# The shared feed-forward of two transformer layers, on 64-row and 64-column halves of TensorE

### Which function is being tuned?

```python
# layer 0 (hidden 1024), layer 1 (hidden 768)
h = h + _L0_attn_ref(_layernorm(h), ...)
z = jax.nn.silu(xf @ sw1.T) * (xf @ sw3.T) @ sw2.T            # layer 0, shared
return (y + z).reshape(Bb, Ss, D)                             # y: the two experts of each token
...
shared = jax.nn.silu(x @ ws_gate) * (x @ ws_up) @ ws_down     # layer 1, shared
alpha = jax.nn.sigmoid(x @ sg_w + sg_b)
return alpha * shared + (1.0 - alpha) * routed
```

### What does the change do?

Gate and up: the 192 features are cut into three parts of 64. The inputs lie twice, on partitions 0 to 63 and 64 to 127, with the parts in another order in the lower half, and the gate weights lie on the upper 64 partitions, the up weights on the lower ones. Each step issues the gate product on rows 0 to 63 and the up product on rows 64 to 127. Down: the weights become the stationary side in blocks of 64 columns, and image 0 of the group goes to the first 64 columns of the array, image 1 to the other 64, so the sums of a group come out turned (features by tokens) in one bank. Once a group, ScalarE copies them out and twelve transposes turn them back. The second layer norm of each layer now writes 64 of its columns twice, its output is transposed in three steps an image half instead of two, the router sums three products of 64 rows instead of two of 96, and the bias of layer 1's gate goes into the exponential instead of an extra row.

```diff
 def shared_up(i, job):
-    for w, bank in ((0, job % 2), (1, 2 + job % 2)):
-        n = 0
-        for k in range(2):
-            at = k * c.shared + q * 128
-            high, low = (x[:, at:at + 128] for x in split[w])
-            for l, r in ((low, XTh), (high, XTh), (high, XTl)):
-                x_ = mm(ps[:, bank, 0:2 * N], l, r[:, k, 2 * two * N:2 * (two + 1) * N], n == 0, n == 5)
-                n += 1
+    high, low = split
+    n = 0
+    for k in range(3):
+        at = k * c.shared + q * 128
+        for l, r in ((low, XTh), (high, XTh), (high, XTl)):
+            for w in range(2):
+                half_ = slice(DH * w, DH * w + DH)
+                x_ = mm(ps[:, 2 * w + job % 2, 0:2 * N], l[half_, at:at + 128], r[half_, k, 2 * two * N:2 * (two + 1) * N], n == 0, n == 8)
+            n += 1
     x_.then_inc(m.gu_full, 1)
...
 def down(job):
-    if q == 0 and two:
-        pe.wait_ge(m.d_used, 4 * two)
-    for t in range(4):
-        x_ = mm(ps[0:P, 4 + t // 2, (t % 2) * D:(t % 2 + 1) * D], gT[:, job % 4, t * P:(t + 1) * P], wd[:, q, :],
-                q == 0 and t % 2 == 0, q == c.sch - 1)
-        if q == c.sch - 1 and t == 1:
-            x_.then_inc(m.d_full, 1)
+    if q == 0 and two >= 2:
+        pe.wait_ge(m.d_used, 4 * (two - 1))
+    for n in range(3):
+        for w in range(2):
+            x_ = mm(ps[DH * w:DH * w + DH, 4 + two % 2, n * N:(n + 1) * N], wd[:, q, n * DH:(n + 1) * DH], gT[:, job % 4, w * N:(w + 1) * N],
+                    q == 0 and n == 0, q == c.sch - 1)
     x_.then_inc(m.gT_used, 1)
+
+def turn_sums(two, w, at_end):
+    pe.wait_ge(m.d_copied, two + 1)
+    if w:
+        pe.wait_ge(m.d_used, 4 * two + (0 if at_end else 2))
+    half_ = slice(DH * w, DH * w + DH)
+    for s in range(2):
+        for n in range(3):
+            x_ = nc.tensor.transpose(ps[0:P, sums_bank(two, w), s * D + n * DH:s * D + (n + 1) * DH],
+                                     turned_sums[two % 2][half_, n, s * P:(s + 1) * P], ident[half_, half_])
+    x_.then_inc(m.d_full, 1)
...
     for job in range(first + 2, end):
...
         down(job - 2)
+        two, q = divmod(job, c.sch)
+        if two not in (0, BEFORE) and q in (2, 3):
+            turn_sums(two - 1, q - 2, False)
...
     down(end - 2)
     down(end - 1)
+    for w in range(2):
+        turn_sums(end // c.sch - 1, w, True)
...
 # ScalarE, in the loop over jobs and at its end
+def copy_sums(two):
+    act.wait_ge(m.gT_used, c.sch * (two + 1))
+    nc.scalar.copy(turned_sums[two % 2], ps[:, 4 + two % 2, 0:3 * N].rearrange("p (k n) -> p k n", k=3)).then_inc(m.d_copied, 1)
...
 # VectorE: the sums of a group in two calls, at jobs 2 and 3 of the next group instead of both at job 1
-    if q == 1 and two not in (0, BEFORE):
-        add(i, two - 1)
+    if q in (2, 3) and two not in (0, BEFORE):
+        add(i, two - 1, q - 2)
...
 # VectorE, second layer norm of each image
     for s in range(2):
-        nc.vector.tensor_scalar(xn2[:, s, :], rows(2 * b + s), mv2[:, s, 0:1], rstd2[:, s:s + 1],
-                                ALU.subtract, ALU.mult).then_inc(m.xn2, 1)
+        for at, w in ((D, DH), (0, D)):
+            x_ = nc.vector.tensor_scalar(xn2[:, s, at:at + w], rows(2 * b + s, w), mv2[:, s, 0:1], rstd2[:, s:s + 1],
+                                         ALU.subtract, ALU.mult)
+        x_.then_inc(m.xn2, 1)
...
 # TensorE, its transposes (both layers) and the router
-        for k in range(2):
-            t_ = nc.tensor.transpose(ps[0:KC, ONE, k * N + s * P:k * N + (s + 1) * P],
-                                     xn2[:, s, k * KC:(k + 1) * KC], ident[0:P, 0:P])
+        for k in range(3):
+            t_ = nc.tensor.transpose(ps[:, ONE, k * N + s * P:k * N + (s + 1) * P],
+                                     xn2[:, s, k * DH:k * DH + 128], ident[0:P, 0:P])
...
-        mm(o_, xT2[0:KC, 0, s * P:(s + 1) * P], wr[0:KC, 0, 0:c.ew], True, False)
-        x_ = mm(o_, xT2[:, 1, s * P:(s + 1) * P], wr[:, 1, 0:c.ew], False, True)
+        for k in range(3):
+            x_ = mm(ps[0:P, ONE, s * c.ew:(s + 1) * c.ew], xT2[0:DH, k, s * P:(s + 1) * P], wr[:, k, 0:c.ew], k == 0, k == 2)
```

More of the change, by code:

```diff
@@ L92 @@
 ROW_PARTS = ((0, 80), (80, P))
-ATT_LOADS = (9, 8)
+ATT_LOADS = (8, 7)
 BEFORE = 2
@@ L114 @@
 HW = P + N
-MADE = 17
+MADE = 16
 def count(entries):
@@ L189, in build @@
         rstd2 = sb("rstd2", [P, 2])
-        xn2 = sb("xn2", [P, 2, D])
-        xT2 = sb("xT2", [KC + 1, 2, N])
+        xn2 = sb("xn2", [P, 2, 256])
+        xT2 = sb("xT2", [128, 3, N])
         qT = sb("qT", [128, HEADS, N])
@@ L211, in build @@
         LG = sb("LG", [P, T, 17])
-        split = [[sb(f"w_{w}_{part}", [KC, 2 * 1024], F32R) for part in ("high", "low")] for w in ("gate", "up")]
+        split = [sb(f"w_{part}", [128, 3 * 1024], F32R) for part in ("high", "low")]
+        turned_sums = [OT[:, 0:3, :], OT[:, 3:6, :]]
         wd = sb("wd", [128, 8, D])
@@ L216, in build @@
         gT = sb("gT", [128, 4, 2 * N])
-        w13_whole = [sb(f"w13_{i}", [128, 2, 2, 512]) for i in range(2)]
+        w13_both = sb("w13_both", [128, 2, 2, 2, 512])
+        w13_whole = [w13_both[:, i, :, :, :] for i in range(2)]
         w13 = [[[x[0:KC, w, :, :].rearrange("p k n -> p (k n)")[:, 0:2 * c.hidden].rearrange("p (k n) -> p k n", k=2) for w in range(2)]
                 for x in w13_whole] for c in L]
-        whole = [x[0:KC, :, :, :].rearrange("p w k n -> p (w k n)") for x in w13_whole]
+        whole = w13_both[:, :, :, :, :].rearrange("p u w k n -> p (u w k n)")
         w2 = [sb(f"w2_{i}", [128, 4, D]) for i in range(2)]
@@ L304, in build, with sums_bank @@
         gathered = [sem(f"gathered{n}") for n in range(2)]
+        def sums_bank(two, w):
+            return 4 + (two + (w if two in (BEFORE - 1, 3) else 0)) % 2
         def layer_signals(i):
@@ L367, in layer_signals @@
             m.d_full = sem(f"d_full_L{i}")
+            m.d_copied = sem(f"d_copied_L{i}")
             m.d_used = sem(f"d_used_L{i}")
@@ L428, in load_shared @@
                 c, m = L[i], S[i]
-                for dst, name in ((whole[0][:, 0:2 * c.shared], "wg"), (whole[1][:, 0:2 * c.shared], "wu")):
-                    sp.dma_start(dst, a[f"{name}{i}"].rearrange("p k n -> p (k n)")).then_inc(m.ld_shared, 16)
+                sp.dma_start(whole[:, 0:3 * c.shared], a[f"wgu{i}"].rearrange("p k n -> p (k n)")).then_inc(m.ld_shared, 16)
                 sp.dma_start(wd[:, 0:c.sch, :], a[f"wd{i}"]).then_inc(m.ld_shared, 16)
@@ L856, in route @@
                     for s in range(2):
-                        o_ = ps[0:P, PS_K, s * c.ew:(s + 1) * c.ew]
-                        mm(o_, xT2[0:KC, 0, s * P:(s + 1) * P], wr[0:KC, 0, 0:c.ew], True, False)
-                        x_ = mm(o_, xT2[:, 1, s * P:(s + 1) * P], wr[:, 1, 0:c.ew], False, True)
+                        for k in range(3):
+                            x_ = mm(ps[0:P, PS_K, s * c.ew:(s + 1) * c.ew], xT2[0:DH, k, s * P:(s + 1) * P], wr[:, k, 0:c.ew], k == 0, k == 2)
                     x_.then_inc(m.router, 1)
@@ L1090, in copy_xT2 @@
                         act.wait_ge(m.xT_saved, b)
-                    nc.scalar.copy(xT2[0:KC, :, :], ps[0:KC, ONE, 0:2 * N].rearrange("p (k n) -> p k n", k=2)).then_inc(m.xT2, 1)
+                    nc.scalar.copy(xT2[:, :, :], ps[:, ONE, 0:3 * N].rearrange("p (k n) -> p k n", k=3)).then_inc(m.xT2, 1)
                 def copy_logits(b):
@@ L1158, in copy_xT2 @@
                         act.wait_ge(m.xT_saved, b)
-                    nc.scalar.copy(xT2[0:KC, :, :], ps[0:KC, PS_X, 0:2 * N].rearrange("p (k n) -> p k n", k=2)).then_inc(m.xT2, 1)
+                    nc.scalar.copy(xT2[:, :, :], ps[:, PS_X, 0:3 * N].rearrange("p (k n) -> p k n", k=3)).then_inc(m.xT2, 1)
                 def copy_k(b):
@@ L1204, in shared @@
             def shared(i, half_):
[L1205 to L1208, removed]
+                c, m = L[i], S[i]
+                def copy_sums(two):
+                    act.wait_ge(m.gT_used, c.sch * (two + 1))
+                    nc.scalar.copy(turned_sums[two % 2], ps[:, 4 + two % 2, 0:3 * N].rearrange("p (k n) -> p k n", k=3)).then_inc(m.d_copied, 1)
+                before = BEFORE * c.sch
+                for job in range(before, c.s_jobs) if half_ else range(4, before):
+                    shared_silu(i, job, job % 2)
+                    two, q = divmod(job, c.sch)
+                    if q == 1 and two not in (0, BEFORE):
+                        copy_sums(two - 1)
+                copy_sums(3 if half_ else BEFORE - 1)
             def experts(i):
@@ L1283, in _ @@
             nc.vector.memset(eps2[:, :], EPS).then_inc(const_made, 1)
-            for t_ in (xT, xT2):
-                nc.vector.memset(t_[KC:KC + 1, :, :], 1.0).then_inc(const_made, 1)
+            nc.vector.memset(xT[KC:KC + 1, :, :], 1.0).then_inc(const_made, 1)
             n_img = 6 * 128 * NP
@@ L1495, in attention0, with rows @@
                 c, m = L[0], S[0]
-                def rows(t):
```

(57 more changed lines are left out.)

39 lines of the change are left out of this document (21 added, 18 removed).

### What did one profiled run look like?

How to read it: one execution, slowest core, us unless ns; L and a number is a source line. 1 busy time by engine, 2 the same in 40 slices (tenths; PEclk the granted TensorE clock), 3 DMA queues, 4 the chain that set the end, 5 groups by cost and what they waited for, 6 DMA issues and landing times.

```text
span 833.0 us, 18813 instructions
## 1 busy us (share of the span) xinstructions
PE 758.6 (91%) x6962; PEld 671.4 (81%) x6962; DVE 408.8 (49%) x979; ACT 264.7 (32%) x796; POOL 212.5 (26%) x369
## 2 busy tenths in 40 slices
PE   2888998779999999999998899999999889889898
PEld 1777777658989999999996677777877789888797
DVE  6466787556811111111455675767657348222144
ACT  2124433324312222222112454453544423133311
POOL 1011322321023444442000111222012210388600
PEclk9799999999999999999999999999999799999999
DMA  7400000003218999994403000000000001377561
GB/s 201 114 2 2 8 8 14 8 7 130 77 53 246 273 274 265 270 270 145 82 1 86 1 8 2 8 8 8 3 7 8 7 7 30 96 212 215 177 123 33
DMA packets 37712, 72.59 MB, mean 87 GB/s; under 512 B 6018, under 2 KB 25391, under 8 KB 37328
## 3 DMA queue, kind: packets, MB, share of 16 engines
q1 hardware_dynamic: 25936, 46.91, 20.6%
q10 hardware_dynamic: 6720, 14.55, 6.1%
q0 software_dynamic: 4992, 10.23, 4.3%
HBM read 63.54 MB, written 8.13 MB: 86 GB/s over the span
## 4 chain that ended last, share of the span: by engine, by line
PE 72%; DVE 13%; issue 5%; DMA 4%; ACT 3%; POOL 2%; POOLq 0%; ACTq 0%; DVEq 0%
PE ps L507 68%; DVE hg L1553 3%; DMA xs<-normal_rows,from_row 3%; DVE ET L1525 2%; PE ps L605 2%; PE ps L977 1%; DVE top L1391 1%; ACT Ex L1076 1%; DVE V L1385 1%; DVE xn L1365 1%; POOL xs L1914 1%; DVE qT L1378 1%; PE ps L552 1%; DVE xn L1548 1%; DMA w<-in_xp 1%
## 5 line engine op out<-in xcount | busy, mean ns | idle before, releaser
L507 PE MATMUL ps<-xsT,w 96*128 96x128 f32 (+1 forms) x1280 | 151.5, 275 | 0.0
L507 PEld LDWEIGHTS ps<-xsT,w 96*128 96x128 f32 (+1 forms) x1280 | 146.3, 184 | 0.2
L1829 DVE TENSOR_TENSOR hg<-sg,ps 128x512 f32<-128x512 f32 (+1 forms) x52 | 29.3, 563 | 168.0 <-PE ps L507 147.5
L1948 POOL TENSOR_TENSOR ve<-mv,eps 82x2 f32<-82x2 f32 x32 | 7.7, 241 | 313.7 <-DVE mv L1427 138.7
L507 PE MATMUL ps<-wd,gT 128*82 128x192 f32 x448 | 82.5, 331 | 0.5 <-ACT LG L1142 0.3
L507 PE MATMUL ps<-xT,wqk 64*128 64x164 f32 (+2 forms) x768 | 77.5, 311 | 4.8 <-DVE V L1385 2.1
L507 PEld LDWEIGHTS ps<-xT,wqk 64*128 64x128 f32 (+2 forms) x768 | 71.0, 193 | 12.2 <-issue 10.8
L1914 POOL DMA_INDIRECT xs<-normal_rows,from_row x52 | 50.9, 979 | 89.2 <-DVE from_row L1845 80.2
L507 PEld LDWEIGHTS ps<-wd,gT 128*82 128x82 f32 x448 | 68.5, 154 | 5.2 <-ACT LG L1142 0.4
L1076 ACT ACTIVATE Ex<-ps,nb 82x82 f32<-82x82 f32 (+1 forms) x192 | 65.9, 358 | 1.2 <-DVE nb L1395 1.1
L1202 ACT ACTIVATE sg<-ps 128x328 f32<-128x328 f32 x56 | 24.6, 443 | 126.2 <-PE ps L507 126.2
(11 more groups left out here) (209 smaller groups left out, 1350.6 us busy)
## 6 DMA issues: line engine op xcount, KB each, us to landing
w<-in_we_gate SPq DMA_DIRECT2D x28, 384.0 KB, 4.6
w<-in_we_up SPq DMA_DIRECT2D x28, 384.0 KB, 4.8
w<-in_we_down ACTq DMA_DIRECT2D x28, 384.0 KB, 4.0
w<-in_we_gate SPq DMA_DIRECT2D x24, 144.0 KB, 2.6
w<-in_we_up SPq DMA_DIRECT2D x24, 144.0 KB
w<-in_we_down ACTq DMA_DIRECT2D x24, 144.0 KB
normal_rows<-xn SPq DMA_DIRECT2D x16, 120.0 KB
XN<-expert_out SPq DMA_DIRECT2D x4, 480.0 KB
```

The source lines that it names most:

```text
L507: return nc.tensor.matmul(o, l, r, start=start, stop=stop, skip_group_check=True)
L1829: nc.vector.tensor_tensor(hg[u][0:c.mc, 0:c.nch, :], sg[u][0:c.mc, 0:w].rearrange("p (c n) -> p c n", c=c.nch), ps[0:c.mc, 3 + u, 0:w].rea ...
```

### How fast was the old version?

| what | us |
|---|---|
| time, median of 3 runs (833.82 to 838.44) | 837.64 |
| the profiled execution's own time | 834.96 |
| its span | 833.0 |
| TensorE busy in the span | 758.6 (91%) |
| VectorE busy | 408.8 (49%) |
| ScalarE busy | 264.7 (32%) |
| GpSimd busy | 212.5 (26%) |
| layer 0, first two groups (with the routing): from, to | 196 to 241 |
| layer 0, last two groups (with the combining): from, to | 390 to 437 |
| layer 1, first two groups: from, to | 677 to 711 |
| layer 1, last two groups: from, to | 791 to 829 |

### What was predicted before the run?

TensorE was taken to bound the four shared feed-forward stretches. Of 42 us saved, 6 for routing, 9 for ends, 4 for transposes inside and 6 for images were taken off: about 17 us gained, to 820 us, range 806 to 832.

### Faster or slower?

The edit cost 0.78% of the run time.

The changed kernel takes 844.16 us (median, 836.16 to 849.46) against 838.04 us before in the same runs; the ratio is 1.0078 with a 95% interval of 1.0051 to 1.0106. It is slower by 0.8%, where 820 us was forecast.

The account below looks back on a forecast made before the run.

Parts of the forecast that it names:

- the images' work: Each image: about 0.5 us more of transposes, router products and normalisation, entered as 6 us lost in the sum.
- the jobs' saving: Shared feed-forward, 56 jobs: gate and up save 0.45 us a job, down 0.3, at most 42 us.
- halves run side by side: Gate and up: 64-row products of 328 columns in one pass overlap, 0.15 us a pair, 1.35 us a job.
- The strongest way to the other side: Gate and up: one-pass half-row products do not overlap, 0.9 us more a job, ending near 875 us; slower given 0.07.
- VectorE's routing holds the first groups back: First halves of the shared stages: routing is one long chain on VectorE, so 6 us of the saving is lost.
- 2 to 2.5 us more at each of four ends: Each of four ends: a copy, twelve transposes and two additions in series, 9 us lost in all.
- The 19 us expected of these stages: First halves, beside the routing: 19 us of saving expected there, about a third of it lost.

### Why was the prediction wrong?

The kernel was forecast to fall from 838 to 820 us and rose to 844 us, by 0.8% (interval 0.5 to 1.1%). The main cause has two parts. First, the second norm, transposes and router products that the change adds to each image lie on its serial chain, and put alone on the kernel before they cost 15.8 us (853.4 us, ratio 1.0189): more than the 14.4 us that the shared part gave in its four stages in the profiled executions. Second, TensorE's granted clock fell from 0.975 to 0.958 on average, which by the spread of the executions of each kernel is worth about 12 us. The first part is shown by an experiment; the second is an estimate, seen in the traces only at places, and it overlaps the first, since the extra work alone already lowered the clock to 0.969.

Three things failed by some 10 us each: two terms of the forecast's sum, the images' work (6 us, measured 15.8 alone) and the jobs' saving (42 us, measured 32), and the clock, which had no term (about 12 us by the estimate).

**That halves run side by side: right.** Gate and up on 64 rows start as pairs every 0.15 us, and twelve down records on 64 columns hold TensorE 0.99 us where 0.95 to 1.0 was forecast. The strongest way to the other side, that half-row products would not overlap, did not happen.

**A job's saving of 0.75 us, 42 us over 56 jobs: mis-sized, 0.57 us, 32 us.** The down product was to save 0.3 us and saves 0.18, because the rows before were misread: the eight old records held 1.17 us, not 1.3. The difference was a delay of 0.13 us of the first gate product behind them (0.28 us between starts instead of 0.15), and with pairs it is still there (0.25). Gate and up were to save 0.45 us and save 0.39, because from the last pair to the down records it is now 0.24 us where it was 0.15. With the old down product put back between the 64-row pairs, the down records held 1.46 us instead of 1.17, and the job 3.00 us against 3.10 of before: without the turned down product nearly the whole saving would have been lost. The Trainium skill, "TensorEngine Tiling (Array Packing)", Key Properties, says that changing the tiling mode drains TensorE; the trace agrees, with 0.09 us more ahead of the old down records between the pairs and 0.29 us more behind them.

**That VectorE's routing holds the first groups back, 6 us: the size came out, the reason only in part.** The 20 jobs of these two stages would give 11.4 us at 0.57, and the stages gave 5.5. But TensorE waited for the routing only 0.92 us in layer 0 and 2.02 in layer 1, where it had not waited before. The rest went to the transposes, the ends and, in layer 0, a clock of 0.58 from 202 to 206 us. So half of the agreement is luck. (The 19 us expected of these stages fit neither their 20 jobs at 0.75 us, 15 us, nor all 28 jobs of the first groups, 21 us.)

**2 to 2.5 us more at each of four ends, 9 us: wrong in kind.** From the last silu product to the last addition the four ends take 4.47, 4.48, 5.80 and 4.29 us, before 4.04, 4.49, 5.25 and 4.24: the shorter down products nearly pay for the copy and the transposes. The price came after the end. The copy and the additions leave TensorE pauses of 0.67 and 1.07 us, a third of 1.42 us follows, and the clock falls to near 0.5 for the first expert tile: 4.2 us more in layer 0 and 4.6 in layer 1, of which 2.1 came back in the rest of layer 1's experts. So the total was near the forecast for another reason, which is luck. With idle products in the pauses the clock stayed at 1.00 and the time from the first row fetch to the first expert product fell from 13.1 and 11.3 us to 9.8 and 6.6. In the total this gained 4.7 us where most of the images' extra work was taken off as well, and none that shows on the changed kernel as it is. In that kernel's trace 2.2 us were lost again to waits for rows in layer 1's experts; where the rest went stays open.

**About 0.5 us more an image, 6 us in all: too small by more than half.** It was 0.89 us in layer 0 and 0.73 in layer 1, 13 us at full clock. The forecast's own 0.5 us over 16 images is 8 us, and it gives no reason for the 6. In layer 0 TensorE and VectorE wait for each other in turn, so the 0.45 us of the norm and the 0.44 us of the router add up in full. With about two thirds of this work taken off again the kernel took 840.0 us, level with before and 4 us less than the changed kernel; with idle products ahead of the experts in both, the same step was worth 9.0 us.

**The clock: not in the prediction at all.** At the end of layer 0's images TensorE waits 2.15 us for VectorE's norm where it waited 1.01 us, and the clock is then 0.57 from 192 to 196 us. Before, it was 1.00 in the stretch that answers to it (186 to 190 us). Two things lengthen this wait, and either seems to be enough: with the extra work put alone on the kernel before, whose jobs are the old ones, TensorE waited 1.49 us and the clock was 0.57 from 190 to 194 us; with the shorter jobs but most of the extra work taken off it waited 1.69 us, and the clock was 0.57 there too. These are single traces, of one execution each.

### What carries over to other kernels?

A faster product is worth what its neighbours let it be: price the change between tile shapes on both sides of it, read the same two distances in the kernel before, since a delay that stands there already is neither saved nor new, and read every preparation step that it needs off the serial chain of the stage where that step runs, not off the stage that gains. Look at the granted clock before work is taken from a stretch that keeps TensorE busy: its pauses grow, and the products behind them may run at half speed. When executions of one kernel differ by more than the change, set their times against their clocks before reading a difference as work.

### What did the runs show of the hardware?

- Changing between 64-row products and products on all rows costs time: eight full-array down records between 64-row pairs held 1.46 us instead of 1.17, and the pair ahead of them 0.24 us instead of 0.15. Eight router records that change between 128 and 64 rows took 0.99 us, eight on 96 and 97 rows 0.69 us.
- Not every delay at a border is of this kind: the first gate product behind the old down records took 0.28 us until the next one, with no 64-row product on either side.
- 64-row pairs of one-pass products with 328 columns start every 0.15 us, as full-array ones do, weight loads included.
- Three pauses of TensorE of 0.67, 1.07 and 1.42 us, with 0.69 and 3.53 us of work between them, were followed by a granted clock of 0.56 (250 to 254 us). Where idle products filled the first two and the last was 0.90 us, it stayed at 1.00.
- The mean clock of one and the same kernel ranges over 0.016 (0.950 to 0.966), and its time over 11 us with it.
